# A second mixture of experts gated inside the attention loop, with an order of its own for the loop's body

## Chip, cores and metric

One NeuronCore of one Trainium2 chip. The metric is the device time of one execution in microseconds (us); lower is better. The kernel before took 1691.31 us (median of 3 runs, 1690.32 to 1692.61).

## The reference

The input x has 16 sequences of 256 tokens and 128 features; LN is a layer norm without weights. Six residual layers follow each other:

```
x = x + 0.5 * FFN0(LN(x))       # three layers with weights of +1 and -1
x = x + LinearAttention(LN(x))
x = x + 0.5 * FFN0(LN(x))
x = x + 0.5 * MoE(LN(x))        # the first mixture
x = x + Attention(LN(x))        # softmax, 16 heads, and two "past" states
x = x + 0.5 * MoE(LN(x))        # the second mixture
```

The mixture, for each of 4096 tokens:

```
logits = x @ Wr + br                      # 8 experts
topw, sel = top_k(logits, 2); topw = softmax(topw)
y_e = gelu(x @ W1[e] + b1[e]) @ W2[e] + b2[e]
out = sum over the two chosen experts of topw * y_e
```

The attention computes q, k, v and the own attention `ctx`, projects it to `output`, asks two past states with `rq = output @ Wrq` (the recurrent attention, each a softmax over 256 keys), takes the mean `rec`, and mixes `output * (1 - gate) + rec * gate` with `gate = sigmoid([output, rec] @ Wg + bg)`.

## The kernel before, in words

The five engines run programs of their own, joined by semaphores; x stays in SBUF as 32 tiles of 128 tokens. The front part (layers 1 to 3) also gates the first mixture. Then come the first mixture's experts, the attention, the second mixture's gate, its experts, and the weighted return of their rows.

**A gate** gives each token its two experts and a row for each in a DRAM table `sorted` that has a region per expert. For a chunk of four tiles: normalised rows (twice, each with its own number as a tag), a transpose, `logits` on TensorE, `choose` (L593: bias, `max`), `pick` (L605: `max_index`), `mark` (L613: one-hot `hot`, `taken`, running counts `before`), a product of `taken` with a triangular matrix and of `before` with ones that gives each row its rank, `place` (L632: rank plus region, reduced to `slot`), and eight indirect DMAs from GpSimd that scatter 128 rows each (L679). In the second mixture these are the `gate=True` parts of `moe_tensor`, `moe_scalar`, `moe_vector` and `moe_gpsimd`, run over eight chunks behind the attention: statistics of all tiles first (`stats_vector`, L58 to L76, with a square root on ScalarE, L84), rows at L813 and L815, transposes at L700, logits at L708, ranks at L718 and L719, 64 scatters. After it, `table` (L832 to L870) turns the counts of the experts into a list of 39 blocks of 256 rows. SyncE waits for the list and for all scatters (L649), then loads the blocks (L656) and the experts' weights (L661). The experts' products are L747 and L757. For the first mixture the gate stands in the front part (L336, L343, L348, L350 on TensorE, L499 the scatters on GpSimd, whose `stat` at L445 to L458 computes the reciprocal root with a power).

**The attention** is a software pipeline over the 16 sequences. `walk` runs the steps of one body; a body holds stages of up to four sequences: `prep` (normalise, transpose, project), `own` (own attention), `mid` with `rec` (output, recurrent queries and attention) and `fin` (gate, mix, add to x, bn_stats). Three walks lead in, `Fori(0, BATCH - 4)` runs the full body 12 times, four walks lead out, the last with `fin` alone. Every engine goes through the same list of events from `step_order` and issues only its own part of each:
- `unit`: scores of two heads (L1244, 4 products of 256 columns) into one of two double banks; ScalarE's exponential empties it (L1354).
- `max`: scores for two heads, the other way round (L1219), into one of three banks (`S_BANKS`); VectorE reduces them to row maxima (L1480).
- `turn`: the maxima of a group transposed (L1225) and copied by ScalarE beside the queries (L1349).
- `pv`: 8 products per half with the values (L1259); `save`: ScalarE's copy (L1335); `flip`: transposed back (L1266), divided by the sums on VectorE (L1507 to L1517).
- `place`: GpSimd writes the masked keys and the queries of a later sequence (L1446, L1449), which SyncE brought in the right partitions by way of DRAM.
- `keep` (GpSimd, L1426, L1431), and once per body the steps of `prep`, `mid` and `fin`, such as `fin mix` (L1537, L1539).

The order is a rule: after each unit come the maxima of the next group at fixed distances, two `pv` after the second unit of a pair, then the `flip` of the pair before, and a list `side` gives the once-only steps a group and a position. The three score banks go round in the order of the events, so a step that takes one waits until VectorE has emptied what was there three such steps ago.

## Time and profile before

| | us |
|---|---|
| median of 3 runs | 1691.31 |
| profiled execution | 1695.25 |
| its span | 1693.4 |
| busy in the span: TensorE, VectorE, ScalarE, GpSimd | 1408.9, 1020.2, 889.8, 529.8 |
| attention's full bodies | about 665 to 1269 |
| lead-out walks | about 1269 to 1396 |
| second gate | 1396 to 1502 |
| second experts, then return | 1502 to 1660, to 1693 |

The span is the time from the first to the last instruction seen by the profiler. A busy share is a sum over stages with different limits; what a change to one stage is worth is read in that stage.

### The profile page before, as it was taken

How to read it: one execution, taken by the hardware profiler on the slowest of the kernel's cores; microseconds unless marked ns; L12 is line 12 of the kernel's file. 1: busy time of each engine (PE TensorE's matmuls, PEld its weight loads, DVE VectorE, ACT ScalarE, POOL GpSimd, SP SyncE). 2: the span in 40 equal slices, each digit the busy share in tenths (PEclk: the TensorE clock that was granted, in tenths of full speed). 3: DMA queues.
4: the chain of work that ended last, by engine and by line, in shares of the span. 5: the costliest groups of instructions: out<-in, count | busy, mean ns of one | idle time of the engine just before them, and what ended most of it. 6: DMA issues, size and time to landing. Idle time of an engine off the chain costs nothing.

```text
span 1693.4 us, 32793 instructions
## 1 busy us (share of the span) xinstructions
PE 1408.9 (83%) x9938; PEld 1068.6 (63%) x9938; DVE 1020.2 (60%) x2877; ACT 889.8 (53%) x1563; POOL 529.8 (31%) x923
## 2 busy tenths in 40 slices
PE   5999998499925789999999999999999873349991
PEld 4788786399913456666666666666666543339990
DVE  4666787222254457787777778777777755502224
ACT  4665665255513446666666667666666550115550
POOL 2443165455512222222112222211220004735551
PEclk9999999599965789999999999999999985569995
DMA  8500011377732210111110111110010000147774
GB/s 286 212 1 1 0 36 38 106 230 224 228 112 63 69 47 17 42 46 46 46 46 16 30 46 46 46 46 24 22 46 17 17 1 27 53 126 223 225 217 151
DMA packets 94847, 138.81 MB, mean 82 GB/s; under 512 B 13955, under 2 KB 71819, under 8 KB 92706
## 3 DMA queue, kind: packets, MB, share of 16 engines
q1 hardware_dynamic: 84050, 120.27, 22.7%
q0 software_dynamic: 9088, 16.88, 2.9%
q8 instruction: 46, 0.75, 0.2%
q10 hardware_dynamic: 1616, 0.53, 0.1%
q14 instruction: 47, 0.39, 0.1%
HBM read 88.66 MB, written 50.79 MB: 82 GB/s over the span
## 4 chain that ended last, share of the span: by engine, by line
PE 50%; DVE 6%; ACT 5%; issue 4%; POOL 4%; DMA 3%; SPq 0%; ACTq 0%; POOLq 0%; DVEq 0%
PE banks L1259 12%; PE banks L1244 11%; PE banks L1219 11%; PE banks L747 4%; PE banks L757 4%; POOL sorted L679 3%; ACT work L1354 3%; PE banks L1266 2%; PE banks L1225 2%; DVE x L947 2%; PE banks L1284 1%; DVE m_rec L1480 1%; DMA shared<-mixed 1%; DVE m_own L1480 1%; ACT q_rec L1349 1%
## 5 line engine op out<-in xcount | busy, mean ns | idle before, releaser
L1354 ACT ACTIVATE work<-banks 128x1024 f32<-128x1024 f32 x384 | 377.7, 1024 | 99.5 <-PE banks L1244 98.7
L1480 DVE TENSOR_REDUCE m_rec<-banks 128x2 fp32r<-128x512 f32 x512 | 334.7, 683 | 75.7 <-PE banks L1219 74.7
L1449 POOL TENSOR_SCALAR parts<-shared,headmask 96x256 fp32r<-96x256 f32 x256 | 117.5, 475 | 464.9 <-PE banks L1225 319.7
L790 ACT ACTIVATE work<-banks,work 128x256 f32<-128x256 f32 x312 | 147.7, 473 | 207.2 <-PE banks L747 207.2
L1219 PE MATMUL banks<-wide,q_rec 96*128 96x512 f32 x512 | 229.1, 456 | 5.1 <-DVE m_rec L1480 4.6
L686 POOL DMA_INDIRECT mixed<-shared,row_index x156 | 153.3, 983 | 169.8 <-DVE shared L922 140.9
L1480 DVE TENSOR_REDUCE m_own<-banks 128x2 fp32r<-128x512 f32 x256 | 169.8, 685 | 48.8 <-PE banks L1219 47.8
L757 PEld LDWEIGHTS banks<-work 128*128 128x128 f32 x1248 | 187.7, 192 | 15.9
L747 PE MATMUL banks<-xn,work 128*128 128x256 f32 x624 | 189.4, 389 | 0.0
L757 PE MATMUL banks<-work 128*128 128x128 f32 x1248 | 188.6, 275 | 0.0
L1244 PE MATMUL banks<-q_rec,wide 128*128 128x256 f32 x1024 | 176.4, 295 | 10.6 <-ACT q_rec L1349 7.0
L1244 PEld LDWEIGHTS banks<-q_rec,wide 128*128 128x128 f32 x1024 | 152.3, 190 | 38.9 <-ACT q_rec L1349 17.9
L909 DVE COPY xn<-banks 128x256 f32<-128x256 f32 x78 | 33.1, 424 | 231.6 <-PE banks L738 231.6
L1259 PE MATMUL banks<-work,v_rec 128*32 128x256 f32 x2048 | 141.0, 388 | 6.5 <-ACT pvs L1335 6.5
L1219 PEld LDWEIGHTS banks<-wide,q_rec 96*128 96x128 f32 x512 | 96.5, 190 | 65.8 <-DVE m_rec L1480 54.9
L510 DVE SCALAR_TENSOR_TENSOR parts<-banks,parts 128x512 fp32r<-128x512 f32 x128 | 84.1, 686 | 70.3 <-ACT parts L359 70.2
L1219 PE MATMUL banks<-parts,q_own 96*128 96x512 f32 x256 | 109.0, 456 | 19.5 <-POOL q_own L1446 10.1
L276 PE MATMUL banks<-parts,k 128*128 128x512 f32 x256 | 107.4, 420 | 0.6 <-DVE parts L510 0.6
L359 ACT ACTIVATE parts<-banks 128x512 fp32r<-128x512 f32 x128 | 71.3, 594 | 63.6 <-PE banks L277 59.8
L277 PE MATMUL banks<-parts,k 128*128 128x512 f32 x256 | 100.4, 392 | 0.0
L747 PEld LDWEIGHTS banks<-xn,work 128*128 128x128 f32 x624 | 98.0, 196 | 1.5
L1244 PE MATMUL banks<-q_own,parts 128*128 128x256 f32 x512 | 91.9, 305 | 4.7 <-ACT work L1354 2.9
(262 smaller groups left out, 2277.2 us busy)
## 6 DMA issues: line engine op xcount, KB each, us to landing
work<-in_experts SPq DMA_DIRECT2D x78, 578.0 KB, 4.1
sorted<-shared SPq DMA_DIRECT2D x16, 1032.0 KB, 17.0
xb<-sorted SPq DMA_DIRECT2D x78, 129.0 KB
shared<-mixed SPq DMA_DIRECT2D x16, 512.0 KB, 3.9
shared<-draft_k SPq DMA_DIRECT2D x48, 128.0 KB, 2.6
shared<-draft_q SPq DMA_DIRECT2D x48, 128.0 KB, 2.6
shared<-draft_rq SPq DMA_DIRECT2D x48, 128.0 KB, 2.6
draft_k<-splits SPq DMA_DIRECT2D x16, 256.0 KB, 2.0
```

The costliest lines, as they stand in the source:

```text
L276: pe.matmul(bank[:, e, :], w, b.h_hi[:, k, :], start=k == 0, stop=False)
L277: mm = pe.matmul(bank[:, e, :], w, b.h_lo[:, k, :], start=False, stop=k == HB - 1)
L686: nc.gpsimd.indirect_dma_start(b.mixed[:, :], bass.IndirectOffsetOnAxis(ap=b.row_index[:, n % DEPTH, h:h + 1], axis=0), b.yrow[:, n % DEPT ...
L747: pe.matmul(bank[:, m, 0:SLOTS], b.wb[:, n % DEPTH, P * m:P * m + P], b.bt[:, n % 2, :], start=True, stop=True).then_inc(s["z_full"], 1)
L757: mm = pe.matmul(bank[:, BLK_Y[n % 2], P * half:P * half + P], b.h[:, n % 2, k, P * half:P * half + P], b.wb[:, n % DEPTH, 512 + P * k:512 ...
L790: nc.scalar.activation(b.h[:, n % 2, m, :], bank[:, m, 0:SLOTS], ACT.Gelu, bias=b.wb[:, n % DEPTH, 1024 + m:1025 + m]).then_inc(s["z_gelu" ...
L1219: pe.matmul(out_s, lhs, rhs, start=True, stop=True).then_inc(s["s_full"], 1)
L1244: mm = pe.matmul(bank[:, st + n // 2, SEQ * (n % 2):SEQ * (n % 2) + SEQ], lhs, rhs, start=True, stop=True)
L1259: mm = pe.matmul(bank[32 * j:32 * j + 32, PV_BANK, 0:SEQ], val, b.p[:, first + j // 2, at:at + SEQ], start=t == 0, stop=t == BT - 1)
L1354: nc.scalar.activation(b.p[:, k.slot("unit", P_SLOTS), :].rearrange("p (a n) -> p a n", a=2), bank[:, st:st + 2, :], ACT.Exp, scale=SCALE) ...
L1449: ins = nc.gpsimd.tensor_scalar(b.k_own[0:QK, 4 * g + h, :], b.k_parts[:, g, 0:SEQ], b.headmask[0:QK, h:h + 1], 1.0, ALU.mult, ALU.mult)
L1480: nc.vector.reduce_max(cols[:, t, at:at + 2 * step:step], src.rearrange("p (a n) -> p a n", a=2), AX.X).then_inc(s["s_free"], 1)
```

## The change

The `gate=True` parts are gone. A new kind of step, `route`, gates one sequence (two tiles) at a time, in the body in which its `fin` has finished: `stat` (GpSimd: reciprocal root and the rows, written twice, with tags), `turn`, `logits`, `rank` (TensorE, through the three score banks, with VectorE behind each), `pick` and `mark` (VectorE), `send` (GpSimd: 4 scatters) and `sent` (GpSimd waits for them, so that rows and slots may be written again). The rows, the transposed rows and the centred x lie in `xb`, which the experts use later. `fin mix` now also aggregates its statistics (`bn_aggr`). The counts run in `running`. Sequence n is gated in the walk that finishes it, so 12 times in the loop and in each of the four walks behind it.

The full body no longer follows the rule: `full_order` sorts its 161 events (153 before, and 8 of `route`) by numbers in `FULL_AT` and `ONCE_AT`, where unit number n of the body stands at 100 n. Against the order before, among others: the flips of recurrent halves come one unit later, a `max` that stood behind the odd unit of some pairs comes before that unit, the recurrent `turn` stands earlier against its unit, `prep x` moves from unit 1 to unit 3, and at the end the last `pv` is no longer divided by the `turn`, while `save` and `prep v` come before `own ctx`. The other walks keep the rule. Cut to its core:

```diff
...
 def moe_sync(sp, nc, b, s):
 
     sp.wait_ge(*s.at("listed", 3))
-    for slot in range(RING):
-        sp.wait_ge(*s.at(f"rows_{slot}", 16 * 2 * CT * NCH // RING))
+    if s.turn == 0:
+        for slot in range(RING):
+            sp.wait_ge(s[f"rows_{slot}"], 16 * 2 * CT * NCH // RING)
+    else:
+        sp.wait_ge(s.routed["t_sent"], ENTRY_SENT * BATCH)
...
-def moe_gpsimd(pool, nc, b, s, gate):
-
-    for c in range(NCH if gate else 0):
-        pool.wait_ge(*s.at("xn_ready", c + 1))
-        pool.wait_ge(*s.at("slot", c + 1))
-        for j in range(CT):
-            for k in range(2):
-                nc.gpsimd.indirect_dma_start(
-                    b.sorted[:, :], bass.IndirectOffsetOnAxis(ap=b.slot[:, c * CT + j, k:k + 1], axis=0),
-                    b.xrow[:, c % RING, j, k, :], None).then_inc(s[f"rows_{c % RING}"], 16)
...
+    if s.turn == 0:
+        counts = b.before[:, TILES, :]
+    else:
+        pe.wait_ge(s.routed["t_hot"], BATCH)
+        counts = b.running[:, BT, :]
+    pe.matmul(bank[:, MOE_TOTAL, 0:NE], b.every[:, :], counts, start=True, stop=True).then_inc(s["total"], 1)
...
-def moe_scalar(act, nc, b, s, layer, gate):
+def moe_scalar(act, nc, b, s):
     bank = b.banks
-    if gate:
-        stats_scalar(act, nc, b, s.stats, layer)
-    for c in range(NCH if gate else 0):
-        act.wait_ge(*s.at("xt_full", c + 1))
-        if c > 0:
-            act.wait_ge(*s.at("lg_full", c))
-        nc.scalar.copy(b.xT[:, :], bank[:, MOE_XT[c % 2], :]).then_inc(s["xt_ready"], 1)
-    act.wait_ge(*s.at("rt_diff", NCH))
+    if s.turn == 0:
+        act.wait_ge(s["rt_diff"], NCH)
+    else:
+        act.wait_ge(s.routed["t_diff"], BATCH)
...
-def moe_vector(v, nc, b, s, layer, stats, gate):
+def moe_vector(v, nc, b, s, stats):
...
-    if gate:
-        xn(0)
-        xn(1)
-        for c in range(NCH):
-            v.wait_ge(*s.at("lg_full", c + 1))
-            choose(v, nc, b, s, c, bank[:, MOE_LG, :], *s.at("lg_ready", c + 1))
-            pick(v, nc, b, s, c)
-            mark(v, nc, b, s, c)
-            if c > 0:
-                ranked(c - 1)
-            if c + 2 < NCH:
-                xn(c + 2)
-        ranked(NCH - 1)
...
+FULL_AT = {
+    "own_max": ((93, 110, 115, 205), (693, 720, 735, 805), (1293, 1375, 1390, 1460), (1893, 1920, 1935, 2005)),
+    "rec_max": ((305, 320, 330, 405, 505, 520, 530, 605), (905, 927, 935, 1005, 1105, 1120, 1130, 1205), (1493, 1520, 1535, 1605, 1705, 1708, 1730, 1805), (2105, 2120, 2135, 2205, 2305, 2320, 2330, 2335)),
+    "own_turn": (325, 930, 1530, 2130),
+    "rec_turn": (730, 1330, 1930, 2360),
+    "save": (340, 590, 745, 955, 1150, 1340, 1555, 1740, 1940, 2165, 2345, 2375),
+    "pv": (310, 510, 710, 910, 1110, 1310, 1510, 1710, 1903, 2110, 2310, 2355),
+    "flip": (105, 525, 780, 1025, 1125, 1380, 1625, 1725, 1980, 2225, 2325, 2425),
+    "place": (940, 1540, 2150, 2460)}
+ONCE_AT = {
+    ("norm", "x", 0): 10,
+    ("mid", "out", 0): 120,
+    ("fin", "ctx", 0): 125,
+    ("prep", "x", 0): 335,
+    ("fin", "gate", 0): 210,
+    ("mid", "rq", 0): 335,
+    ("fin", "mix", 0): 610,
+    ("prep", "k", 0): 615,
+    ("prep", "q", 0): 740,
+    ("fin", "mix", 1): 1135,
+    ("route", "stat", 0): 1140,
+    ("keep", "out", 0): 1145,
+    ("route", "turn", 0): 1735,
+    ("route", "logits", 0): 1810,
+    ("route", "pick", 0): 1815,
+    ("route", "mark", 0): 1820,
+    ("route", "rank", 0): 2085,
+    ("route", "send", 0): 2090,
+    ("own", "ctx", 0): 2352,
+    ("prep", "v", 0): 2350,
+    ("route", "sent", 0): 2352}
...
+def full_order():
+
+    pairs = [(kind, g, half) for g in range(NG) for kind in ("own", "rec") for half in range(PAST if kind == "rec" else 1)]
+    at = [(place, (what, kind, g, 0, 0)) for (what, kind, g), place in ONCE_AT.items()]
+    for n, (kind, g, half) in enumerate(pairs):
+        at += [(100 * (2 * n + u), ("unit", kind, g, 2 * half + u, 0)) for u in range(2)]
+        at += [(FULL_AT["pv"][n], ("pv", kind, g, half, t)) for t in range(2)]
+        at += [(FULL_AT["save"][n], ("save", kind, g, half, 0)), (FULL_AT["flip"][n], ("flip",) + pairs[n - 1] + (0,))]
+    for g in range(NG):
+        own, rec = (("own", g + 1), ("rec", g + 1)) if g + 1 < NG else (("next", 0), ("rnext", 0))
+        at += list(zip(FULL_AT["own_max"][g], maxima(*own))) + list(zip(FULL_AT["rec_max"][g], maxima(*rec)))
+        at += [(FULL_AT["own_turn"][g], ("turn",) + own + (0, 0)), (FULL_AT["rec_turn"][g], ("turn",) + rec + (0, 0))]
+        at += [(FULL_AT["place"][g], ("place", kind, g, 0, 0)) for kind in ("k", "q", "rq")]
+    for _, event in sorted(at, key=lambda pair: pair[0]):
+        yield event
+
+
 def step_order(own, mid, rec, prep, fin):
 
+    if own and rec and fin and prep:
+        yield from full_order()
+        return
...
+        yield from (("route", kind, 0, 0, 0) for kind in ("stat", "turn", "logits", "pick", "mark", "rank", "send", "sent"))
...
-        side[1, last_at] += [("fin", "mix", 1, 0, 0)]
+        side[1, last_at] += [("fin", "mix", 1, 0, 0), ("route", "stat", 0, 0, 0)]
+        side[2, last_at] += [("route", "turn", 0, 0, 0)]
+        side[3, 0] += [("route", kind, 0, 0, 0) for kind in ("logits", "pick", "mark")]
+        side[3, min(3, last_at)] += [("route", "rank", 0, 0, 0), ("route", "send", 0, 0, 0)]
...
+        elif what == "route" and kind == "turn":
+            pe.wait_ge(s["t_rows"], ENTRY_ROWS * k.at("fin") + ENTRY_ROWS)
+            for j in range(BT):
+                mm = pe.transpose(out_s[:, tiles[j]], b.entry_rows[:, j, 0, 0:C], b.ident[:, :])
+            mm.then_inc(s["s_full"], 1)
+            k.mark["route"] = k.at("s")
+        elif what == "route" and kind == "logits":
+            pe.wait_ge(s["s_free"], k.mark["route"] + 1 + S_SLOTS)
+            for j in range(BT):
+                mm = pe.matmul(out_s[:, NE * j:NE * j + NE], b.entry_xT[:, tiles[j]], b.wr[:, :], start=True, stop=True)
+            mm.then_inc(s["s_full"], 1)
+        elif what == "route" and kind == "rank":
+            pe.wait_ge(s["t_hot"], k.at("fin") + 1)
+            pe.matmul(out_s[:, 0:BT * NE], b.lower[:, :], b.taken[:, 0, 0:BT, :].rearrange("p j e -> p (j e)"),
+                      start=True, stop=False)
+            pe.matmul(out_s[:, 0:BT * NE], b.every[:, :], b.running[:, 0:BT, :].rearrange("p j e -> p (j e)"),
+                      start=False, stop=True).then_inc(s["s_full"], 1)
...
+    def route(kind, e):
+        entry = k.at("fin")
+        if kind == "stat":
+            n = ENTRY_STATS * entry
+            done = s["t_stat"]
+            whole, half, t, r = (b.entry_ln[:, row, :] for row in range(4))
+            mean, var = b.mv[:, 0:BT, 0], b.mv[:, 0:BT, 1]
+            pool.wait_ge(s["t_mv"], BT * entry + BT)
+            nc.gpsimd.tensor_tensor(whole, var, b.eps[:, 0:BT], ALU.add).then_inc(done, 1)
+            for j in range(BT):
+                nc.gpsimd.tensor_tensor(b.centred[:, j, :], b.x[:, bass.ds((e - 3) * BT + j, 1), :],
+                                        mean[:, j:j + 1].to_broadcast([P, C]), ALU.subtract).then_inc(s["t_centred"], 1)
+            pool.wait_ge(done, n + 1)
+            nc.gpsimd.tensor_tensor(r, whole, b.half_power[:, 0:BT], ALU.pow).then_inc(done, 1)
+            nc.gpsimd.tensor_scalar(half, whole, 0.5, None, ALU.mult).then_inc(done, 1)
...
+            pool.wait_ge(s["t_clear"], entry + 1)
+            each = [P, BT, 2, C]
+            nc.gpsimd.tensor_tensor(b.entry_rows[:, :, :, 0:C], b.centred[:, :, None, :].to_broadcast(each),
+                                    r[:, :, None, None].to_broadcast(each), ALU.mult).then_inc(s["t_rows"], 1)
+            nc.gpsimd.tensor_copy(b.entry_rows[:, :, :, C].bitcast(U32),
+                                  b.own_rows[:, bass.ds((e - 3) * BT, BT), :]).then_inc(s["t_rows"], 1)
+        elif kind == "send":
+            pool.wait_ge(s["t_slot"], entry + 1)
+            pool.sem_inc(s["t_going"], 1)
+            for j in range(BT):
+                for n in range(2):
+                    nc.gpsimd.indirect_dma_start(
+                        b.sorted[:, :], bass.IndirectOffsetOnAxis(ap=b.slot[:, j, n:n + 1], axis=0),
+                        b.entry_rows[:, j, n, :], None).then_inc(s["t_sent"], 16)
+        elif kind == "sent":
+            pool.wait_ge(s["t_sent"], ENTRY_SENT * entry + ENTRY_SENT)
+            pool.sem_inc(s["t_clear"], 1)
...
-            nc.vector.bn_stats(b.bn[:, bass.ds(tile, 1), :], xs).then_inc(b.bn_done, 1)
+            v.sem_inc(s["t_bn_read"], 1)
+            nc.vector.bn_stats(b.bn[:, g, :], b.x[:, bass.ds(tile, 1), :]).then_inc(s["t_bn"], 1)
+            v.wait_ge(s["t_bn"], BT * k.at("fin") + g + 1)
+            v.sem_inc(s["t_bn_read"], 1)
+            nc.vector.bn_aggr(b.mv[:, g, :], b.bn[:, g, :]).then_inc(s["t_mv"], 1)
+        elif what == "route" and kind == "turn":
+            v.wait_ge(s["s_full"], k.at("s") + 1)
+            nc.vector.tensor_copy(b.entry_xT[:, :], src[:, 0:SEQ]).then_inc(s["s_free"], 1)
+        elif what == "route" and kind == "logits":
+            n, picks = k.at("s"), ENTRY_PICKS * k.at("fin")
+            lg = b.lg[:, 0:BT, :]
+            v.wait_ge(s["s_full"], n + 1)
+            nc.vector.tensor_tensor(lg, src[:, 0:BT * NE].rearrange("p (j e) -> p j e", e=NE),
+                                    b.br[:, None, :].to_broadcast([P, BT, NE]), ALU.add).then_inc(s["s_free"], 1)
+            v.wait_ge(s["s_free"], n + 1 + S_SLOTS)
+            nc.vector.tensor_copy(b.running[:, 0, :], b.running[:, BT, :]).then_inc(s["t_pick"], 1)
+            for j in range(BT):
+                nc.vector.max(b.top[:, j, :], b.lg[:, j, :]).then_inc(s["t_pick"], 1)
...
+        elif what == "route" and kind == "rank":
+            n, picks = k.at("s"), ENTRY_PICKS * k.at("fin")
+            rank, hot = b.rank[:, 0:BT, :], b.hot[:, 0, 0:BT, :, :]
+            v.wait_ge(s["s_full"], n + 1)
+            nc.vector.tensor_tensor(rank, src[:, 0:BT * NE].rearrange("p (j e) -> p j e", e=NE),
+                                    b.region[:, None, :].to_broadcast([P, BT, NE]), ALU.add).then_inc(s["s_free"], 1)
+            v.wait_ge(s["s_free"], n + 1 + S_SLOTS)
+            nc.vector.tensor_tensor(hot, hot, rank[:, :, None, :].to_broadcast([P, BT, 2, NE]),
+                                    ALU.mult).then_inc(s["t_pick"], 1)
+            v.wait_ge(s["t_pick"], picks + 10)
+            nc.vector.tensor_reduce(b.slotf[:, 0:BT, :], hot, AX.X, ALU.add).then_inc(s["t_pick"], 1)
+            v.wait_ge(s["t_pick"], picks + 11)
+            v.wait_ge(s["t_clear"], k.at("fin") + 1)
+            nc.vector.tensor_copy(b.slot[:, 0:BT, :], b.slotf[:, 0:BT, :]).then_inc(s["t_slot"], 1)
...
```

## Rows read from the trace of the kernel before

**Rows 1.** Stretches (us: PE, PEld, DVE, ACT, POOL busy; granted clock; DMA share; GB/s).
```profile
1316.00:1354.00 38.00, 33.76 (x271) 22.05 (x271) 27.62 (x63) 23.42 (x36) 2.39 (x6) 1.00 0.06 19
1354.00:1396.00 42.00, 33.10 (x248) 20.59 (x247) 23.76 (x60) 22.47 (x36) 0.40 (x1) 0.89 0.01 1
1396.00:1502.00 106.00, 29.24 (x131) 27.81 (x132) 47.49 (x281) 8.61 (x14) 61.72 (x64) 0.50 0.13 42
```

**Rows 2.** The chain that ended last, second gate: start, length, what.
```profile
1416.05 1.06 POOL sorted L679
1417.11 0.31 issue
...
1496.21 2.47 DMA sorted<-work,slot
...
1501.84 5.57 DMA xb<-sorted
```

**Rows 3.** The same chain, first long piece of two successive loop bodies.
```profile
816.26 1.03 ACT work L1354
...
866.55 1.02 ACT work L1354
```

**Rows 4.** Stretches: one loop body, and a part of its last third.
```profile
815.90:866.20 50.30, 48.52 (x402) 32.87 (x401) 39.82 (x89) 34.08 (x56) 10.95 (x26) 1.00 0.12 39
...
850.13:854.00 3.87, 3.65 (x34) 2.32 (x32) 3.23 (x9) 2.33 (x4) 2.19 (x5) 1.00 0.00 0
```

**Rows 5.** Instructions in order of time, from the attention's last to the first chunk's slots.
```profile
1396.06 0.29 DVE L1539 BATCH_NORM_STATS2 bn<-x 128x6 f32<-128x128 f32 x1
...
1404.60 0.19 DVE L595 TENSOR_TENSOR lg<-banks,br 128x32 f32<-128x32 f32 x1 [2.72 <-PE banks L708]
...
1406.68 0.77 DVE L628 TENSOR_TENSOR before<-before,taken 128x8 f32<-128x8 f32 x4
...
1414.31 0.18 DVE L634 TENSOR_TENSOR rank<-banks,moe_c 128x32 f32<-128x32 f32 x1
...
1415.04 0.17 DVE L642 CAST slot<-slotf 128x8 uint32<-128x8 f32 x1
```

**Rows 6.** Groups of instructions: count, busy us, mean ns, idle before.
```profile
L448 POOL TENSOR_TENSOR ln<-ln,half_power 128x4 f32<-128x4 f32 x24 | 24.9, 1038 | 2.0
L450 POOL TENSOR_TENSOR ln<-ln 128x4 f32<-128x4 f32 x24 | 4.8, 199 | 1.9
...
L483 POOL TENSOR_TENSOR x<-x,pb 128x512 f32<-128x512 f32 x8 | 10.2, 1273 | 1.4 <-ACT work L362 1.4
...
L909 DVE COPY xn<-banks 128x256 f32<-128x256 f32 x78 | 33.1, 424 | 231.6 <-PE banks L738 231.6
```

**Rows 7.** Gate work on TensorE: the chain at half clock, then the timeline at full clock.
```profile
1408.88 1.12 PE banks L700 x4
1410.00 1.52 PE banks L708 x8
```
```profile
291.47 1.03 PE L343 MATMUL banks<-wr,work 128*128 128x8 f32 x8 [0.77 <-ACT work L432]
```

**Rows 8.** The chain inside that loop body: pieces that aren't TensorE.
```profile
842.62 0.37 ACT q_rec L1349
...
853.58 0.37 ACT q_rec L1349
...
860.70 0.70 DVE m_rec L1480
...
862.66 0.37 ACT pvs L1335
```

**Rows 9.** Table of blocks after the first gate: first and last instruction.
```profile
305.88 0.16 DVE L832 COPY shared<-banks 128x8 f32<-128x8 f32 x1
...
311.24 0.20 DVE L870 TENSOR_SCALAR beyond<-shared 128x78 uint32<-128x78 f32 x1
```

**Rows 10.** A GpSimd instruction and a VectorE one beside it; then all of that line.
```profile
835.75 1.84 POOL L1449 TENSOR_SCALAR parts<-shared,headmask 96x256 fp32r<-96x256 f32 x4 [26.46 <-PE banks L1225]
...
836.33 0.43 DVE L1517 TENSOR_TENSOR w_raw<-w_raw,rec_tmp 128x64 f32<-128x64 f32 x1
```
```profile
L1517 DVE TENSOR_TENSOR w_raw<-w_raw,rec_tmp x64: 224/225/432, 635.0 to 1390.3; 128x64 f32<-128x64 f32 x64
```

More of the change, by code:

```diff
@@ L137, in at @@
     def at(self, name, count):
-        before = 0 if name in GATE_COUNTS else MOE_COUNTS[name]
-        return self.sems[name], count + self.turn * before
+        return self.sems[name], count + self.turn * MOE_COUNTS[name]
 A_AT = tuple(range(NCH))
@@ L689, in moe_gpsimd, with moe_tensor @@
                 oob_is_err=False).then_inc(s[f"sent_{n % DEPTH}"], 16)
-def moe_tensor(pe, nc, b, s, gate):
+def moe_tensor(pe, nc, b, s):
     bank = b.banks
-    def turn_x(c):
-        pe.wait_ge(*s.at("xn_ready", c + 1))
-        if c > 1:
-            pe.wait_ge(*s.at("xt_ready", c - 1))
-        for j in range(CT):
-            mm = pe.transpose(bank[:, MOE_XT[c % 2], P * j:P * j + P], b.xrow[:, c % RING, j, 0, 0:C], b.ident[:, :])
-        mm.then_inc(s["xt_full"], 1)
-    def logits(c):
-        pe.wait_ge(*s.at("xt_ready", c + 1))
-        if c > 0:
-            pe.wait_ge(*s.at("lg_ready", c))
-        for j in range(CT):
-            mm = pe.matmul(bank[:, MOE_LG, NE * j:NE * j + NE], b.xT[:, P * j:P * j + P], b.wr[:, :],
-                           start=True, stop=True)
-        mm.then_inc(s["lg_full"], 1)
-    def ranks(c):
-        pe.wait_ge(*s.at("hot", 2 * c + 2))
-        pe.wait_ge(*s.at("counted", CT * c + CT + 1))
-        if c > 0:
-            pe.wait_ge(*s.at("rank_read", c))
-        out = bank[:, MOE_RANK, 0:CT * NE]
-        pe.matmul(out, b.lower[:, :], b.taken[:, c % 2, :, :].rearrange("p j e -> p (j e)"), start=True, stop=False)
-        pe.matmul(out, b.every[:, :], b.before[:, CT * c:CT * c + CT, :].rearrange("p j e -> p (j e)"),
-                  start=False, stop=True).then_inc(s["rank_full"], 1)
-    if gate:
-        turn_x(0)
-        for c in range(NCH):
-            if c + 1 < NCH:
-                turn_x(c + 1)
-            logits(c)
-            if c > 0:
-                ranks(c - 1)
-        ranks(NCH - 1)
-    pe.matmul(bank[:, MOE_TOTAL, 0:NE], b.every[:, :], b.before[:, TILES, :], start=True, stop=True).then_inc(s["total"], 1)
+    if s.turn == 0:
[4 more added lines that the diff above has]
+    pe.matmul(bank[:, MOE_TOTAL, 0:NE], b.every[:, :], counts, start=True, stop=True).then_inc(s["total"], 1)
     def turn_block(n):
@@ L1079, in step_order @@
         yield "place", kind, NG - 1, 0, 0
+    if fin:
+        yield "route", "sent", 0, 0, 0
     if not rec:
@@ L1120, in count_event @@
         pass
+    elif what == "route":
+        k.add("s", int(kind in ("turn", "logits", "rank")))
     elif kind in ("k", "q", "rq"):
@@ L1192, in body @@
     def body(what, kind, g, u, t, e):
-        uses_s = what in ("max", "flip") or what != "place" and kind in ("k", "q", "rq")
+        uses_s = (what in ("max", "flip") or what == "route" and kind in ("turn", "logits", "rank")
+                  or what != "place" and kind in ("k", "q", "rq"))
         uses_st = what in ("turn", "unit", "prep", "own", "mid", "past", "fin") and not uses_s
@@ L1329, in body @@
     def body(what, kind, g, u, t, e):
-        if what in ("max", "pv", "flip", "keep", "norm", "place"):
+        if what in ("max", "pv", "flip", "keep", "norm", "place", "route"):
             return
@@ L1419, in body @@
     def body(what, kind, g, u, t, e):
-        if what == "keep":
+        if what == "route":
+            route(kind, e)
+        elif what == "keep":
             if k.fin:
```

118 lines of the change are left out of this document (72 added, 46 removed).

## Prediction

> **What bounds the kernel now.** I read the busy shares by stretch first. Behind the attention, from 1396 to 1502 us, lies a stage of 106 us in which TensorE is busy 29.24 us at a granted clock of 0.50, and GpSimd is the busiest engine with 61.72 us [rows 1]. The chain of waits says what it does there: it issues scatters. The first starts at 1416.05 and the 64th at 1496.21 us; each takes about 0.96 us and 0.31 us of issue, so one per 1.27 us. The last lands 2.47 us after its start, and the experts' first load follows from there [rows 2]. This stage is a gate that nothing covers.
>
> The second view is one body of the attention loop. Two like pieces of the chain stand 50.3 us apart [rows 3], and the loop runs 12 times. TensorE is busy 48.52 of 50.30 us, VectorE 39.82, ScalarE 34.08 and GpSimd 10.95 [rows 4]: TensorE sets the pace, VectorE is next, GpSimd has 39 us free. What the chain holds besides TensorE are short turns of other engines: two copies of q_rec of 0.37 us, a late maximum of 0.70 us and a copy of pvs of 0.37 us in the second half of the body [rows 8].
>
> **The stage behind the attention.** The change gates each sequence in the attention's steps; behind the last one only its own two tiles are left. I cost that rest from the last bn_stats of before (1396.06 + 0.29 = 1396.35 us [rows 5]):
> - two aggregations, about 0.2 us each like the small VectorE operations [rows 5], with the second sequence behind the first: 0.5 us;
> - GpSimd's statistics and rows: one power of 1.04 us, six small ones of 0.20 us, two subtractions of 128x128 at about 0.46 us (between 0.20 us for 4 elements a partition and 1.27 us for 512), the product of 128x512 at 1.27 us, the tags 0.20 us, and some 10 gaps of 0.08 us [rows 6]: 5.4 us;
> - TensorE at half clock [rows 7]: two transposes 0.6 us, four logits passes 0.8 us, four rank passes 0.8 us, with 0.3 us more each for the signals: 3.1 us;
> - the copy between them, 0.42 us [rows 6], and its signal: 0.5 us;
> - logits to counts: 2.85 us for four tiles (1404.60 to 1407.45 [rows 5]), without the two maxima, two index searches and two additions of half the tiles some 2.1 us;
> - ranks to slots: 0.9 us (1414.31 to 1415.21 [rows 5]); then 0.5 us until GpSimd starts.
> That is 13.0 us, to 1409.3. Four scatters start 1.27 us apart, the last at 1413.1 us. Before it was 1496.2: **83.1 us less**. The block table takes 5.6 us [rows 9], from about 1408.8 to 1414.4; the last scatter lands at 1415.6, so the scatters still end last, by 1 us. From there on nothing changes: the wait, the load of 5.57 us [rows 2] and the first expert products at half clock. The sqrt and the table loads of ScalarE leave a stage where it was busy 8.61 of 106 us [rows 1], and cost or give nothing: GpSimd's scatters covered them, and now the 19 us of this rest cover the one load for gelu.
>
> **The loop body, 12 times.** Added on TensorE: two transposes (four take 1.12 us at half clock, so two at full clock 0.3 us or less), four logits and four rank passes. Eight such passes take 1.03 us at full clock [rows 7], so about 1.2 us together, all of it on the bounding engine. Added on VectorE: two aggregations 0.4, the copy 0.42, logits to counts 2.1, ranks to slots 0.9 us: 3.9 us, to 43.7 of 50.3. It hides only where VectorE has room. Around the unit that now carries the choice and the ranks, it is busy 3.23 of 3.87 us [rows 4], so the 3 us there run ahead into the three score banks; what is late next is a maximum, and behind it TensorE's next score product. I take 0.5 us. Added on GpSimd: 5.4 us of statistics and 4 x 1.27 us of scatters: 21.5 of 50.3 us, hidden. The statistics are asked for in the second group and read by TensorE some eight units later, about 9 us, against 5.4. Queued behind them on GpSimd are keep and the placing of groups 1 to 3; the first reader of these is in the next body. SP issues no more than before; its queue is passed by nothing. The wait for the scatters, at the body's end, stands before the last placing, with 2.5 us to wait at most and 20 us until its reader.
>
> Taken away by the places: the turns of the recurrent maxima now have other products behind them, which covers the two copies of 0.37 us; the last pv is no longer split by a turn, and the save and the values stand before the context's transpose, which covers the copy of pvs of 0.37 us [rows 8]; the transpose of the next x leaves the crowded start, where exponentials free the banks (some 0.3 us). Together 1.4 us, and up to 0.7 us more if the flips, now later, free VectorE before the late maximum [rows 8]. I count half of that. The sum per body is 1.2 + 0.5 - 1.4 - 0.35 = about 0, and **0 us** is what I take for the 12. No row shows the new order. The ends: all four covered waits and the late maximum gained and no bank late gives -1.0 us per body, -12 us; nothing gained by the places and VectorE's 3 us exposed by a third gives +2.2 us, +26 us. I take the middle, as removals and additions are of one size.
>
> **The last bodies.** Three further walks hold the same steps in the old order. TensorE is busy 33.76 of 38 us in one [rows 1], so it has little room: its 1.2 us each, **+3.5 us** (0 if hidden in its idle time, 8 if VectorE's copy and choice show too).
>
> **Sum.** The profiled execution took 1695.25 us, its span 1693.4. 1695.25 - 83.1 + 3.5 = 1615.7. The median of the runs is 1691.31, 3.9 lower: 1611.7. I say **1611 us**. A difference of 0.2%, 3.4 us, is about what can be told from no change.
>
> **One engine behind another.** GpSimd's maskings stood at 835.75 us, and VectorE's sum of two SBUF operands beside them took 0.43 us, where the median of this line is 0.225 us [rows 10]. The new GpSimd product lasts 1.27 us [rows 6], the scatters 0.96 us [rows 2]. If such a sum has to wait out each of them, a body loses up to 1.3 us. The Trainium skill, "SBUF — State Buffer", section "Who interferes with whom", says that a VectorE instruction with two SBUF inputs and a GpSimd instruction that reads SBUF exclude each other for the whole instruction. By that rule the sum of this text would be some 15 us higher where the two always meet; the trace agrees in kind, with 0.43 against 0.225 us. But the 48 maxima of a body read PSUM, few of its sums fall beside GpSimd, and the line's minimum and median lie 1 ns apart [rows 10]. So it carries a rival and not the forecast.
>
> **Rivals.**
> - *The places bring more than they cost.* For it: 1.8 us of a body in which TensorE isn't busy, and the pieces of [rows 8]. Against: VectorE rises to 43.7 us. 12 x -1.0: 1599 us. Chance 0.24.
> - *VectorE becomes the second bound*, by late banks or by waiting behind GpSimd's longer instructions. For it: 3.23 busy of 3.87 us where the choice comes in [rows 4], and [rows 10]. +1.3 us per body: 1627 us. Chance 0.25.
> - *The change doesn't fully do what it says:* GpSimd falls behind, and the scatters of the last sequences still queue up at the end. Four sequences have 16 scatters, 20 us, of which 12 to 20 would show: 1628 us. Against: GpSimd is busy 2.39 and 0.40 us in the last walks [rows 1]. Chance 0.04.
> - *Slower than before.* Place: TensorE's transpose of the gated rows, which waits in order for GpSimd; every later score product queues behind it. Price: whatever GpSimd needs beyond the 9 us it has. It decides once a body loses 80/12 = 6.7 us, so with statistics of about 16 us where I have 5.4: then above 1695. Chance 0.02.
>
> **How the numbers follow.** The forecast, 1605 to 1618 us, has 0.45. The range takes in the first rival and the second up to +1.9 us per body: **1594 to 1636 us**; outside lie the slower case and the far ends. Faster by over 0.2% 0.97, within it 0.01, slower 0.02.
>
> **What the changed profile would show.** Right: some 19 us, not 102, between the end of the attention's last bn_stats and the landing of the last scatter, with 4 scatters in them; a body of 50.3 us, within 0.5; TensorE 49.7 and VectorE near 44 us busy in it; no copy of q_rec in its chain. Wrong: a body above 51.5 us with TensorE waiting for VectorE at its score products, a VectorE sum of 1 us or more beside GpSimd's product, a wait of TensorE for the gated rows, or scatters that start late in the last walks.

## The result, and the profile after

The changed kernel took 1646.5 us (median of 4 runs, 1645.4 to 1649.6) beside 1692.0 us for the one before (4 runs, 1690.3 to 1693.0): a ratio of 0.9735, with a 95% interval of 0.9718 to 0.9752. The forecast was 1611 us with a range of 1594 to 1636. The side was right; the time lies 35 us above the forecast and outside the range.

**The stage behind the attention came out nearly as worked out.** The chain of waits of the changed kernel there (start, length, what), from the last `bn_stats` to the experts' first products:

```profile
1436.68 0.30 DVE bn L1593
...
1437.39 0.19 POOL entry_ln L1433
...
1440.37 1.04 POOL xb L1452
...
1441.69 0.68 PE banks L1309 x2
1442.39 0.44 DVE xb L1599
1442.83 0.14 issue
1442.96 1.01 PE banks L1315 x4
...
1447.88 0.18 DVE slot L1648
1448.10 0.78 issue
1448.88 1.11 POOL sorted L1461
...
1452.82 2.56 DMA sorted<-xb,slot
...
1458.51 3.88 DMA xb<-sorted
...
1463.13 3.49 PE banks L706 x10
```

From the end of the last `bn_stats` (1436.68 + 0.29 = 1436.97; the chain's 0.30 takes in the step to what follows) to the start of the fourth scatter, 1452.82, are 15.85 us; before, the same stretch ended with the 64th scatter and took 99.86 us (1396.35 to 1496.21 [rows 2, 5]). So 84.0 us went, against 83.1 forecast. The time ahead of the loop is 0.7 us longer. From the thirteenth gate activation (`fin gate` on ScalarE) to the end of the last `bn_stats`, the walks behind the loop, are 129.0 us where they were 124.3: 4.7 us longer against 3.5. Behind the last scatter 2.5 us went that I hadn't forecast: the first load of the experts took 3.88 us where it took 5.57 [rows 2], and its first ten products 3.49 us where they took 4.27. In these products the granted clock goes from 0.50 to 1.00 at about 1465.7 us, 2.6 us after the first of them; before it did so only behind them, at about 1512.7 us. With the loop, below, that makes 0.7 + 35.2 + 4.7 - 84.0 - 2.5 = -45.9 us; the span went from 1693.4 to 1647.7, by -45.7.

**The loop didn't.** From the first gate activation to the thirteenth are 637.74 us, where they were 602.53: a body of 53.14 us, not 50.21. That is 2.93 us more, 12 times: **35.2 us**. It is as much as the miss because the other differences from the forecast nearly cancel: 0.7 ahead of the loop, 1.2 in the walks, -0.9 in the gate's rest and -2.5 behind it make -1.5, and the median lies 3.0 us below the profiled execution, where I took 3.9. Stretches of the changed kernel (us: PE, PEld, DVE, ACT, POOL busy; clock; DMA share; GB/s), the first one body:

```profile
936.60:989.70 53.10, 49.82 (x412) 34.19 (x411) 43.84 (x109) 34.73 (x56) 18.67 (x41) 1.00 0.13 42
```

The work in it is what was forecast: TensorE 49.8 us and VectorE 43.8, up from 48.52 and 39.82 [rows 4]. TensorE's idle time grew too, from 1.8 us of a body to 3.3. The chain of that body leaves TensorE for long at three places. The first is at the second `fin mix`:

```profile
956.02 0.28 DVE m_rec L1533
956.30 0.33 issue
956.63 0.21 DVE inv L1560
...
957.60 0.43 DVE x L1590
958.08 0.09 issue
958.17 0.30 DVE bn L1593
...
958.72 0.70 DVE m_rec L1533
```

The second is the choice, as one long row of VectorE instructions between a copy and a maximum:

```profile
968.64 0.42 DVE xb L1599
969.11 0.63 PE banks L1315 x4
969.76 0.19 DVE lg L1604
...
971.54 0.18 DVE running L1630
971.74 0.05 DVE running L1633
971.84 0.70 DVE m_own L1533
972.59 0.44 PE banks L1254 x2
```

The third is the join of two bodies, and there the timeline (start, length, engine, line, what) shows an instruction that had changed its length:

```profile
983.75 1.83 POOL L1500 TENSOR_SCALAR parts<-shared,headmask 96x256 fp32r<-96x256 f32 x4
983.98 0.22 DVE L1566 TENSOR_TENSOR w_raw<-banks,inv 128x64 f32<-128x64 f32 x1
984.67 1.94 DVE L89 TENSOR_SCALAR xn<-x,ln 128x128 f32 x2 [0.47 <-issue]
...
986.53 0.68 DVE L1533 TENSOR_REDUCE m_own<-banks 128x2 fp32r<-128x512 f32 x1
...
987.26 0.50 PE L1207 MATMUL banks<-parts,q_own 96*128 96x512 f32 x1 [1.42 <-DVE m_own L1533]
```

The norm of the next sequence's x (L89, two instructions) takes 1.94 us beside GpSimd's maskings (L1500), and the maximum behind it, on which TensorE waits, is late by as much.

The three places don't weigh the same. While the chain runs over VectorE, TensorE may still have other products, so what a place costs is read from TensorE's own rows (in brackets its idle time and what ended it). At the first two places:

```profile
959.46 0.44 PE L1213 MATMUL banks<-ident,m_rec 128*128 128x128 f32 x2 [0.18 <-DVE m_rec L1533]
...
969.11 0.61 PE L1315 MATMUL banks<-wr,xb 128*128 128x8 f32 x4 [0.28 <-DVE xb L1599]
...
972.59 0.44 PE L1254 MATMUL banks<-ident,pvs 128*128 128x128 f32 x2 [0.17 <-DVE m_own L1533]
```

That is 0.18 us at the mix and 0.45 around the choice, against 1.42 at the join, the last row of the fence before.

The norm's group of instructions in the loop, 700 to 1250 us (count, busy us, mean ns, idle before), of before and then of after:

```profile
L89 DVE TENSOR_SCALAR xn<-x,ln 128x128 f32 x22 | 6.8, 346 | 0.5
```

```profile
L89 DVE TENSOR_SCALAR xn<-x,ln 128x128 f32 x20 | 18.7, 976 | 4.7 <-issue 4.7
```

The view of that line alone, after (count: ns shortest/median/longest), shows that the hold falls on one instruction of a pair, for the median hardly moves:

```profile
L89 DVE TENSOR_SCALAR xn<-x,ln x32: 331/344/1690, 513.9 to 1252.4; 128x128 f32 x24, 128x128 f32<-128x128 f32 x8
```

### The profile page after: what moved, and what is told of

Its sections match the earlier page's. It is cut to its first block, busy times and chain, and to the rows that moved or that the text cites. A ratio compares the mean times of both kernels' runs of the same rounds, so it can differ in the third digit from the quotient of the medians.

```text
span 1647.7 us, 33493 instructions
## 1 busy us (share of the span) xinstructions
PE 1403.1 (85%) x9970; PEld 1065.8 (65%) x9970; DVE 1040.0 (63%) x2961; ACT 890.7 (54%) x1551; POOL 592.1 (36%) x1101
## 4 chain that ended last, share of the span: by engine, by line
PE 70%; DVE 12%; issue 5%; DMA 5%; ACT 3%; POOL 2%; SPq 1%; DVEq 1%; ACTq 0%; POOLq 0%
PE banks L1207 11%; PE banks L1247 10%; PE banks L1232 9%; PE banks L706 8%; PE banks L716 8%; PE banks L271 3%; PE banks L272 3%; DVE m_rec L1533 2%; PE banks L1254 2%; PE banks L1213 2%; DVE m_own L1533 2%; DVE x L871 2%; DMA shared<-mixed 2%; PE banks L1272 1%; POOL sorted L494 1%
## 5 line engine op out<-in xcount | busy, mean ns | idle before, releaser
L1359 ACT ACTIVATE work<-banks 128x1024 f32<-128x1024 f32 x384 | 383.7, 1025 | 131.9 <-PE banks L1232 130.4
L1500 POOL TENSOR_SCALAR parts<-shared,headmask 96x256 fp32r<-96x256 f32 x256 | 117.6, 474 | 367.0 <-DMA shared<-draft_k 259.0
L1232 PE MATMUL banks<-q_rec,wide 128*128 128x256 f32 x1024 | 180.5, 299 | 10.4 <-ACT w_raw L1385 5.1
L1232 PEld LDWEIGHTS banks<-q_rec,wide 128*128 128x128 f32 x1024 | 149.0, 192 | 28.6 <-ACT w_raw L1385 8.9
L1207 PE MATMUL banks<-parts,q_own 96*128 96x512 f32 x256 | 118.0, 480 | 38.3 <-DVE m_own L1533 24.4
L1461 POOL DMA_INDIRECT sorted<-xb,slot x64 | 64.0, 999 | 171.8 <-DVE slot L1648 157.1
## 6 DMA issues: line engine op xcount, KB each, us to landing
xb<-sorted SPq DMA_DIRECT2D x78, 129.0 KB
```

Source lines behind the costliest of these rows:

```text
L1207: pe.matmul(out_s, lhs, rhs, start=True, stop=True).then_inc(s["s_full"], 1)
L1232: mm = pe.matmul(bank[:, st + n // 2, SEQ * (n % 2):SEQ * (n % 2) + SEQ], lhs, rhs, start=True, stop=True)
L1359: nc.scalar.activation(b.p[:, k.slot("unit", P_SLOTS), :].rearrange("p (a n) -> p a n", a=2), bank[:, st:st + 2, :], ACT.Exp, scale=SCALE) ...
L1500: ins = nc.gpsimd.tensor_scalar(b.k_own[0:QK, 4 * g + h, :], b.k_parts[:, g, 0:SEQ], b.headmask[0:QK, h:h + 1], 1.0, ALU.mult, ALU.mult)
```

## The experiments

The theories. **A**: VectorE's added work is done in order ahead of maxima that TensorE waits for, and is exposed. **B**: the new order is itself worse than the old. **C**: the norm is held by GpSimd's maskings, which the four scatters pushed to the join of the bodies. A body's length is always the time from the first gate activation to the thirteenth, over 12, in the profiled execution; ratios are to the kernel before, run beside each.

**The order and the added steps apart.** In the first run the changed kernel goes back to the old rule, with the `route` steps at the places they have in the other walks:

```diff
 def step_order(own, mid, rec, prep, fin):
-    if own and rec and fin and prep:
-        yield from full_order()
-        return
```

> The second mixture is gated inside the loop as in the changed kernel, but the full body keeps the order of before (the rule), with the route steps where the rule puts them. The body took 50.2 us before and 53.1 us after, between two activations of the gate. If VectorE's added work costs the 2.9 us, whatever the order (theory A), the body stays at 53 to 54.5 us and the kernel at 1645 to 1665 us: the new order then covers 0 to 1.4 us of it. If the new order itself is what is slow (theory B), the body falls to about 51.5 us and the kernel to about 1627 us.

Measured: 1661.7 us, ratio 0.9818 (0.9802 to 0.9835), body 54.46 us. In the second, the kernel before gets `full_order` with its numbers and nothing of `route`:

```diff
+    if own and rec and fin and prep:
+        yield from full_order()
+        return
```

> The kernel before with the new order of the full body and none of the route steps; the gate stays behind the attention. Theory A (the added work costs it): the body is at or under 50.2 us, by my sum of what the places bring about 48.5 us, so the kernel takes 1671 to 1691 us. Theory B (the order is slow): the body takes over 51.5 us and the kernel over 1707 us.

Measured: 1684.7 us, ratio 0.9965 (0.9951 to 0.9979), body 49.60 us. The four bodies:

| us per body | without route | with route | added |
|---|---|---|---|
| old order | 50.21 | 54.46 | 4.25 |
| new order | 49.60 | 53.14 | 3.54 |
| gained by the order | 0.61 | 1.32 | |

B falls: the order is better in both. But it brings 0.61 us where I had counted 1.75, and the added steps cost 3.54 us where I had counted 1.7. In the chain of the unrouted kernel in the new order the copies of q_rec and pvs [rows 8] are gone, and pieces of VectorE stand in it at two of the three places above, the second `mix` and the join (L89, then a maximum):

```profile
936.58 0.77 DVE x L1582
...
937.70 0.69 DVE m_rec L1525
...
961.58 0.12 DVE xn L89
...
962.11 0.70 DVE m_own L1525
```

Why the order brings so little can be read in the kernel before. The three pieces of [rows 8] in the last third are 0.37, 0.70 and 0.37 us long, but TensorE's own rows there show it idle for less, 0.93 us in all:

```profile
854.00 0.74 PE L1244 MATMUL banks<-q_rec,wide 128*128 128x256 f32 x4 [0.22 <-ACT q_rec L1349]
...
861.44 0.50 PE L1219 MATMUL banks<-wide,q_rec 96*128 96x512 f32 x1 [0.33 <-DVE m_rec L1480]
...
863.08 0.64 PE L1259 MATMUL banks<-work,v_rec 128*32 128x256 f32 x8 [0.38 <-ACT pvs L1335]
```

**The norm away from the maskings.** It goes from the body's start behind the second unit:

```diff
-    ("norm", "x", 0): 10,
+    ("norm", "x", 0): 215,
```

> The changed kernel with one number other: the normalising of the next x stands at 215 instead of 10, behind the gate of the step fin. At 10 it meets GpSimd's maskings, and its two instructions take 1.94 us together where they took 0.62 us before. If VectorE waits there for GpSimd and TensorE for VectorE (theory C: exclusion is a part of the loss), each takes about 0.33 us again, and the body gets 0.8 to 1.5 us shorter: 1629 to 1638 us. If something else holds the body's start, the two are short but the body stays within 0.3 us of 53.1.

Measured: 1626.0 us, ratio 0.9606 (0.959 to 0.9622), body 51.49 us, and every norm at 336 to 346 ns. One number of the table gives 1.65 us per body, 19.8 us, and C holds as far as this goes: some 1.3 us are the held instruction (1.94 less 0.62). The rest may be that the norm no longer stands ahead of the join's maximum; the next two runs bear on that.

**The choice spread out.** `pick`, `mark` and `rank` are put behind different maxima, one to three units later:

```diff
-    ("route", "pick", 0): 1815,
-    ("route", "mark", 0): 1820,
-    ("route", "rank", 0): 2085,
-    ("route", "send", 0): 2090,
+    ("route", "pick", 0): 1910,
+    ("route", "mark", 0): 2112,
+    ("route", "rank", 0): 2220,
+    ("route", "send", 0): 2222,
```

> The changed kernel with VectorE's choice cut in pieces: pick at 1910 and mark at 2112, each behind a pv, rank at 2220 and send at 2222 (1815, 1820, 2085 and 2090 before). Same work. In the changed kernel logits, pick and mark run as one block of 2.1 us of VectorE, and no TensorE work is in the chain for about 5 us around it. If the block is what TensorE waits for (theory A, place by place), the body gets 0.7 to 2 us shorter: 1622 to 1638 us. If only VectorE's sum counts, it stays within 0.4 us of 53.1 us.

Measured: 1623.7 us, ratio 0.9595 (0.9579 to 0.9611), body 51.21 us. Taken alone this would read as 1.93 us for A. It isn't: the norm's instructions take 346 ns here too, without having been moved. The scatters now end only as the join comes, GpSimd waits for their landing while the norm runs, and the maskings follow behind it:

```profile
969.85 0.96 POOL L1461 DMA_INDIRECT sorted<-xb,slot  x1 [0.30 <-issue]
970.85 0.62 DVE L89 TENSOR_SCALAR xn<-x,ln 128x128 f32 x2 [0.47 <-issue]
972.81 1.85 POOL L1500 TENSOR_SCALAR parts<-shared,headmask 96x256 fp32r<-96x256 f32 x4 [1.99 <-DMA sorted<-xb,slot]
```

So the two edits are put together (`pick` to `send` as above, and the norm at 215):

> Both edits of the two runs before: the choice in pieces and the normalising at 215. Their bodies took 51.2 us (spread) and 51.5 us (normalising), from 53.1. In the spread kernel GpSimd's maskings had moved away too, and the normalising took 0.62 us again. If the spread kernel gained all but 0.3 us from that (theory C), this one stays at 50.9 to 51.3 us and 1618 to 1626 us. If both gains are of different sources and add up (theory A), it comes to about 49.6 us and 1605 us.

Measured: **1621.1 us**, ratio 0.9573 (0.9557 to 0.9589), body 50.99 us. With the norm safe, the spread is worth 51.49 - 50.99 = 0.50 us per body. And with the norm unheld in both, its other place is worth 51.21 - 50.99 = 0.22 us, which with the 1.3 us of the hold makes most of the 1.65. No version has a lower ratio than this one; below it is called the fastest.

**Which engine has no room.** On the kernel as changed, VectorE gets 0.7 us more per body (one maximum and one index search more for each of two tiles, into unused parts of the buffers), and in another run TensorE 1.03 us more (each pass for the logits is made three times):

```diff
+                nc.vector.max_index(b.idx[:, BT + j, :], b.top[:, j, :], b.lg[:, j, :])
+                nc.vector.max(b.top[:, BT + j, :], b.lg[:, j, :])
```

```diff
-            for j in range(BT):
+            for j in [*range(BT)] * 3:
                 mm = pe.matmul(out_s[:, NE * j:NE * j + NE], b.entry_xT[:, tiles[j]], b.wr[:, :], start=True, stop=True)
```

> The changed kernel with VectorE's choice made 0.7 us longer per body: two index searches and two maxima more, into parts of buffers that nothing reads. Theory A (the block is what TensorE waits for): the body grows by 0.5 to 0.7 us, 6 to 8.5 us over the 12, to 1653 to 1656 us. If the block is hidden (TensorE's own work or the body's start sets the length), it grows by less than 0.2 us.

> The changed kernel with the logits products done three times in place, eight passes more per body, 1.03 us of TensorE by the rows at full clock. They stand where TensorE is ahead of VectorE. Theory A: a good part of them is covered only if VectorE has other work then; but VectorE waits for these logits, so the block behind them comes later: the body grows by 0.8 to 1.0 us, 1656 to 1659 us. If TensorE is idle there for want of banks that don't hang on the logits, it grows by less than 0.4 us.

Measured: VectorE's 0.7 us made the body 0.40 us longer (53.55; 1654.4 us, ratio 0.979, 0.9764 to 0.9815), TensorE's 1.03 us made it 1.20 longer (54.34; 1666.0 us, ratio 0.9838, 0.9822 to 0.9854). Both engines' work shows there. The medians of the runs, 7.9 and 19.5 us above the kernel as changed over 16 walks that gate, say 0.49 and 1.22. The same two edits on the fastest version:

> The version with the choice spread and the norm moved (1621.1 us, body 50.99 us), with 8 more passes for the logits on TensorE, each pass done three times over. In the change as made the same edit cost 1.20 us per body for 1.03 us of work. If TensorE bounds the body now, which is my account of the 1.4 us that are left above the unrouted order: body 52.0 to 52.2 us, 1634 to 1637 us. If VectorE's order still sets the pace and TensorE has room: under 51.4 us, under 1628 us.

> The same base, with one more maximum and one more index search per tile on VectorE: 0.7 us of VectorE's work, which cost 0.40 us per body in the change as made. If the spread took VectorE's chain off the path: body 51.0 to 51.15 us, 1621 to 1624 us. If VectorE's work is still exposed as it was: 51.4 us, 1626 us or more.

Measured: TensorE's 1.03 us made the body 1.05 us longer (52.04; 1637.9 us, ratio 0.9689, 0.966 to 0.9718). VectorE's 0.7 us made it 0.03 us longer (51.02; 1620.5 us, ratio 0.958, 0.9564 to 0.9596). So in this version more work for TensorE is paid in full, and as much as 0.7 us more for VectorE is hidden, at 42.5 us busy of 51 before the edit. From VectorE's side the same is seen where three of its small operations go to GpSimd:

```diff
-            nc.vector.tensor_tensor(taken, hot[:, :, 0, :], hot[:, :, 1, :], ALU.add).then_inc(s["t_pick"], 1)
+            nc.gpsimd.tensor_tensor(taken, hot[:, :, 0, :], hot[:, :, 1, :], ALU.add).then_inc(s["t_pick"], 1)
...
```

> The same base, with the chosen experts' sum and the two running counts (three of VectorE's small operations, some 0.6 us with their gaps) done by GpSimd. If VectorE no longer bounds: body 50.9 to 51.0 us, within 2 us of 1621. If its work is exposed at over half: body 50.6 us, 1616 us. It comes out worse only if the rank product then waits for GpSimd, which has about 9 us until then.

Measured: 1622.1 us, ratio 0.9588 (0.9563 to 0.9614), body 51.07 us: nothing to be had there.

**The second mix moved.** On the fastest version, the last place of VectorE in the chain is tried elsewhere:

```diff
-    ("fin", "mix", 1): 1135,
-    ("route", "stat", 0): 1140,
+    ("fin", "mix", 1): 1312,
+    ("route", "stat", 0): 1314,
```

> The spread kernel with the normalising at 215, and the second mix (with its bn_stats and aggregation, and GpSimd's stat behind it) at 1312 and 1314 instead of 1135 and 1140: behind a pv, where VectorE is idle. In the changed kernel 3.4 us of the chain around this step hold no TensorE work. Theory A: it helps by 0.3 to 1.2 us per body against the kernel without it, 4 to 14 us. If the register work of these instructions or the wait for ScalarE sets it wherever it stands, no gain within 0.2 us.

Measured: 1630.5 us, ratio 0.9631 (0.9615 to 0.9647), body 51.80 us, 0.81 longer. A miss. The mix still stands in the chain (949.97 to 951.66 in one body, with the maximum behind it), and two more rows of late maxima with a flip's sums follow from 954.6 to 959.1. Here a crowded place wasn't relieved by a move into the next one.

**Do the scatters hold VectorE, or only the maskings?** On the kernel as changed, the scatters go behind GpSimd's last placing:

```diff
-    ("route", "send", 0): 2090,
+    ("route", "send", 0): 2470,
...
-    ("route", "sent", 0): 2352}
+    ("route", "sent", 0): 2475}
```

> The change as made (1646.5 us, body 53.14 us, norm 1.94 us for two), with the four scatters behind GpSimd's last placing instead of ahead of it, and the wait for them last. Theory: the scatters only push the maskings onto the norm, and a scatter doesn't hold VectorE. Then the two instructions of the norm take 0.62 us in the loop though scatters run beside them, and the body is 51.3 to 51.8 us, 1624 to 1630 us. Rival: a scatter holds VectorE as a masking does. Then the norm takes over 1.3 us and the body stays at 52.7 us or more, 1641 us or more.

Measured: the norm is back at 347 ns, as the theory said, though not beside the scatters as expected: in one body it starts at 982.64 us, when the last scatter has ended (981.43 + 0.96 = 982.39). Yet the time is 1644.1 us, ratio 0.9716 (0.9698 to 0.9734), and the body 52.99 us, as the rival said. The maskings, no longer behind the scatters, now run at 966.17 us, in the middle of the choice. Groups of VectorE in the loop of this kernel, 700 to 1250 us:

```profile
L1625 DVE TENSOR_TENSOR hot<-moe_c,idxf 128x32 f32<-128x32 f32 x11 | 4.8, 433 | 0.4
L1630 DVE TENSOR_TENSOR running<-running,taken 128x8 f32<-128x8 f32 x11 | 4.5, 410 | 0.4
L1628 DVE TENSOR_TENSOR taken<-hot 128x16 f32<-128x16 f32 x11 | 4.5, 405 | 0.4
L1633 DVE TENSOR_TENSOR running<-running,taken 128x8 f32<-128x8 f32 x11 | 3.5, 316 | 0.4
```

The same lines in the kernel as changed:

```profile
L1625 DVE TENSOR_TENSOR hot<-moe_c,idxf 128x32 f32<-128x32 f32 x11 | 2.1, 192 | 0.4
...
L1628 DVE TENSOR_TENSOR taken<-hot 128x16 f32<-128x16 f32 x11 | 1.9, 175 | 0.4
L1630 DVE TENSOR_TENSOR running<-running,taken 128x8 f32<-128x8 f32 x11 | 1.8, 168 | 0.5 <-DVE taken L1628 0.2
L1633 DVE TENSOR_TENSOR running<-running,taken 128x8 f32<-128x8 f32 x11 | 1.8, 167 | 0.4
```

Four instructions rise from 0.70 to 1.56 us together. From the end of the flip ahead of the choice to the flip behind it are 5.97 us (963.06 to 969.03) where there were 4.95 (967.64 to 972.59): 1.0 of the 1.3 us that the norm gave back. TensorE's idle time ahead of that flip is 1.18 us, where it was 0.17. So the rival's number came for a reason that neither side of this expectation had: the maskings held VectorE at both places, and at both TensorE was waiting on VectorE. Beside the scatters themselves, a VectorE sum of two SBUF operands (L1570, at 978.96 us in the kernel as changed) takes 0.27 us where it mostly takes 0.22. That one starts just ahead of its scatter; in the loops of all these kernels 13 such sums start while a scatter runs, and take 0.24 to 0.26 us. 31 more are met by a scatter that starts after them, and take 0.28 us at most. So the scatters hold such a sum by 0.06 us at most. Whether they hold a norm isn't shown, as none ran beside one.

## Why the prediction failed

The direction and the gate's 83 us were right. **The step that failed is the loop body at 0 us.** Its terms, by the runs (differences of body lengths from one kernel to the next, which add up by construction):

| term per body, us | predicted | measured | by |
|---|---|---|---|
| TensorE's transposes and passes, and what else is left | +1.2 | +1.39 | fastest version less new order unrouted |
| VectorE's gate, exposed | +0.5 | +0.50 | norm moved, with and without the spread |
| VectorE held by GpSimd, and the norm at the join | 0 | +1.65 | norm moved or not |
| gained by the places | -1.75 | -0.61 | the two orders, unrouted |
| sum | about 0 | +2.93 | |

- *TensorE's work* was sized about rightly, and more of it is paid one for one (1.05 for 1.03 us added on the fastest version). Its busy time rose by 1.13 us (49.45 less 48.32, one body each) in the fastest version; the other 0.26 us of the 1.39 aren't taken apart. The two kernels also have the norm at different places; with it at the same place and unheld (the choice spread alone) the difference is 51.21 - 49.60 = 1.61 us.
- *VectorE's gate* was put at 0.5 us without a working ("I take"). That the runs gave 0.50 is luck; the added 0.7 us of the other run shows that this work was exposed at over half there.
- *The gain of the places* was mis-sized. I took each non-TensorE piece of the chain as time to be had, 1.4 and 0.35 us, out of 1.8 us of idle time in the whole body. A piece of 0.37 us of ScalarE on the chain was 0.22 us of idle TensorE, and the maximum of 0.70 us was 0.33. And where a wait goes from a chain the next one shows: TensorE's idle time fell only from 1.68 us (50.21 less 48.53) to 1.28 us (49.60 less 48.32).
- *The exclusion* stood in the prediction as a rival with 0.25 and 1.3 us per body, for 1627 us. It is the largest single part of the miss, 1.65 of 2.93 us, and I had tied it to the wrong pair. I looked at GpSimd's new instructions (the product, the scatters) and at VectorE's sums of two SBUF operands. What met were two old instructions, the maskings and the norm, because the maskings were queued behind the scatters: they start at 981.24 us, as the last scatter ends (980.24 + 0.96). In the new order without `route` the last of them end at 950.3 us, and the norm follows at 961.58. The prediction did name what is queued behind the statistics, "keep and the placing of groups 1 to 3", and asked only who reads them, not whom they run beside. The Trainium skill, "SBUF — State Buffer", section "Who interferes with whom", says that a copy, cast or tensor_scalar on VectorE can enter a mode with two ports and then excludes GpSimd, and that one engine waits out the other's whole instruction. The trace agrees for the tensor_scalar at L89, 346 ns on average before and up to 1690 ns after, and here it waited out more than one instruction: two maskings and one or two of the copies behind them. The rule for two SBUF inputs, which the prediction cited, holds as well, for `hot` (192 to 433 ns) and `taken` (175 to 405 ns) in the run with the scatters last.
- *The sum over the bodies* was also too narrow in its ends: the upper end had +2.2 us per body, from TensorE's 1.2 us and a third of VectorE's 3 us, with nothing for a hold. The hold and the exposed work add up, and I had them as one rival of 1.3 us.
- *The walks* cost 4.7 us for 3.5 forecast, with TensorE's work and the old order; *the rest of the gate* 15.85 us against 16.8, of which GpSimd's statistics were 4.2 and not 5.4 us: the power on two elements a partition took 0.72 us, where I used the 1.04 us of four [rows 6], and the product of 128x512 took 1.04, not 1.27 us.

Of the signs that I gave for a wrong forecast the first came, a body above 51.5 us with TensorE waiting for VectorE at its score products; no VectorE sum beside the product reached 1 us. The slower case (the transpose waiting in order for GpSimd) and the case of scatters queueing at the end didn't come: behind the last walk stand four scatters, 1.27 to 1.41 us apart.

What stays open: the order's 1.32 us with `route` against 0.61 without isn't taken apart. In the routed kernel under the old rule the hold is there too, and longer: its norms took 1470 ns on average and up to 2583, where the changed kernel's took 976, and at 1048.48 us TensorE waits 1.51 us for one. So the 4.25 us of the table aren't TensorE's and VectorE's work alone; how much of the 1.32 us is the hold no run shows, as none moved the norm there. The other open piece is the experts' first load, 1.7 us shorter after the change than before.

## What to carry to other kernels

When an in-order engine gets new work, don't stop at whether it has the time: shift everything queued behind it and look at what then runs beside what, old instructions included. Here an "idle" engine's elementwise work over SBUF lengthened another engine's by a factor of two to seven, and it cost time where a third engine waited. And credit a new order with at most the idle time that the bounding engine shows in its own rows at the places to be covered, not with the length of the chain's pieces, then only part of it, because a removed wait can uncover the next. Adding a known piece of work, once on either engine, tells in two runs which of them has room left.

## What the runs showed of the hardware that I hadn't expected

- A VectorE tensor_scalar of 128x128 beside GpSimd's tensor_scalar of 96x256 in a row took up to 1.69 us instead of 0.35 in the changed kernel, and up to 2.58 in the one with the old order. One masking lasts 0.47 us, so it waited out more than one of them, and the copies between them. How many it waited for differs: the 63 that started under a masking or a copy in these kernels took 0.41 to 2.58 us, and each ended 0.08 to 0.20 us behind the end of one of them.
- A VectorE sum of two SBUF operands (L1570) mostly waits out just the masking that it meets: of 207 that started under one in these kernels, 199 ended 0.06 to 0.11 us behind its end. Four of the others started within 0.09 us of its end and took 0.83 to 0.85 us, past the next masking as well.
- VectorE's tensor_tensor on as little as 128x8 elements from SBUF went from 168 to 410 ns beside the same maskings. So tiny operations are held too, and this one by more than its own length.
- A scatter issued by GpSimd (0.96 us) hardly held such a sum: at most 0.28 us, where it mostly takes 0.22.
- Moving the scatters some 3 us later in the body (from 7.4 to 4.2 us ahead of the join) changed its length by only 0.15 us, while two effects of over 1 us behind it nearly cancelled.
